# Attention and a quantised feed-forward layer: both phases in one block, with the weight turns and the masks moved

## The diff under test

Both phases become one block. From step 38 on, each step also runs four chunks after its tile stages; the feed-forward buffers lie in attention's buffers and banks. Up to chunk 40 all chunks are turned in one bank, later ones alternate between two. All weight stages move two steps earlier, and the three turns are spread over one odd step; two small operations on weight factors move from VectorE to GpSimd. Half of the masks are built before the first statistics; the third mask is made by ScalarE from the second, and TensorE waits for the masks in its first scores instead of at its start.

```diff
-W_LOAD = 4
-W_MAXIMA = 6
-W_FACTORS = 6
-W_NORM = 6
-W_POWERS = 7
-W_ROUND = 7
-W_BACK2 = 8
-W_CLAMP = 8
-W_TURN0 = 8
-W_TURN1 = 9
-W_TURN2 = 9
+W_LOAD = 2
+W_MAXIMA = 4
+W_FACTORS = 4
+W_NORM = 4
+W_POWERS = 5
+W_ROUND = 5
+W_BACK2 = 6
+W_CLAMP = 6
+W_TURN0 = 7
+W_TURN1 = 7
+W_TURN2 = 7
+CHUNK_STEP = 38
+CHUNK_LAGS = 7
+PER_STEP = 4
+TAIL = (TILES + TURN_H - CHUNK_STEP) * PER_STEP
...
-def steps(stages):
+def steps(stages, chunk_stages):
-    last = max(lag for lag, _ in stages)
-    for step in range(TILES + last):
+    for step in range(CHUNK_STEP + ceil((CHUNKS + CHUNK_LAGS) / PER_STEP)):
         for lag, stage in stages:
             if 0 <= step - lag < TILES:
                 stage(step - lag)
+        first = (step - CHUNK_STEP) * PER_STEP
+        for chunk in range(first, first + PER_STEP):
+            for lag, stage in chunk_stages:
+                if 0 <= chunk - lag < CHUNKS:
+                    stage(chunk - lag)
...
+        banks = s_ps[:, :, :, :].rearrange("p r g c -> p r (g c)")
+        g_ps, u_ps, y_ps = banks[:, 0:2, :], banks[:, 2:4, :], o_ps
+        t_ps = (turn[:, :].bitcast(BF16), turn16)
+        def t_bank(c):
+            return c % 2 if c > TAIL else 0
...
         def _(pe):
             pe.wait_ge(identb_ready, 3)
-            pe.wait_ge(consts_ready, CONSTS)
-            pe.wait_ge(picks_ready, 1)
...
             def scores(n):
                 u = n % 2
+                if n == 0:
+                    pe.wait_ge(consts_ready, CONSTS)
+                    pe.wait_ge(picks_ready, 2)
...
             def turn_weights(n, kind):
-                wait(pe, th_free, hiddens_until(step - 1))
+                wait(pe, th_free, hiddens_until(step if kind == 2 else step - 1))
...
+            def turn_chunk(c):
+                pe.wait_ge(iq_ready, c + 1)
+                wait(pe, iT_ready, c if t_bank(c - 1) == t_bank(c) else c - 1)
...
-            steps([(SCORE, scores), at(W_TURN1, turn_weights, 1), (TURN_Q, turn_q), at(WEIGH, weigh, 0),
-                   at(W_TURN2, turn_weights, 2), (TURN_K, turn_k), (SCORE, turned_scores),
-                   (SCORE, turn_maxima), (SCORE, mask_turned), (SCORE, subtract_maxima),
-                   at(WEIGH, weigh, 1), at(W_TURN0, turn_weights, 0), (TURN_H, turn_hidden)])
+            steps([(SCORE, scores), at(W_TURN0, turn_weights, 0), (TURN_Q, turn_q), at(WEIGH, weigh, 0),
+                   at(W_TURN1, turn_weights, 1), (TURN_K, turn_k), (SCORE, turned_scores),
+                   (SCORE, turn_maxima), (SCORE, mask_turned), (SCORE, subtract_maxima),
+                   (TURN_H, turn_hidden), at(WEIGH, weigh, 1), at(W_TURN2, turn_weights, 2)],
+                  [(0, products), (5, turn_chunk), (6, down)])
...
-            steps([(HIDDEN, hidden), at(W_TURN1, copy_weights, 1), (TURN_Q, copy_q),
-                   (NORMALISE, normalise), at(W_TURN2, copy_weights, 2), (TURN_K, copy_k),
-                   (WIDEN_H, widen), (COPY_VALS, copy_values), (SCORE, copy_maxima), (SCORE, exponentials),
-                   at(W_TURN0, copy_weights, 0), (TURN_H, copy_hidden)])
+            steps([(HIDDEN, hidden), at(W_TURN0, copy_weights, 0), (TURN_Q, copy_q),
+                   (NORMALISE, normalise), at(W_TURN1, copy_weights, 1), (TURN_K, copy_k),
+                   (WIDEN_H, widen), (TURN_K, scale_mask), (SCORE, copy_maxima), (SCORE, exponentials),
+                   (TURN_H, copy_hidden), (COPY_VALS, copy_values), at(W_TURN2, copy_weights, 2)],
+                  [(1, silu), (5, copy_chunk), (3, widen_chunk), (2, factor)])
```

More of the change, by code:

```diff
@@ L25 @@
 from contextlib import ExitStack
+from math import ceil
 import numpy as np
@@ L222, in attention_phase @@
         outputs = o_ps[:, :, 0:HO * HV].rearrange("p o (h e) -> p o h e", e=HV)
+        famax = sb("famax", [P, 2, NB], F32)
+        fpowr = sb("fpowr", [P, 2, NB], I32)
+        finv = sb("finv", [P, 2, NB], I32)
+        ffac = sb("ffac", [P, 3, NB], BF16)
+        rows_pT = pT[:, :, :, :, :].rearrange("p a b g c -> p (a b g c)")
+        sg, inter, y = (rows_pT[:, i * 2 * D:(i + 1) * 2 * D].rearrange("p (s d) -> p s d", d=D)
+                        for i in range(3))
+        rows_qT = qT[:, :, :, :].rearrange("p s g c -> p (s g c)")
+        fzb = rows_qT.bitcast(BF16)[:, 0:2 * D].rearrange("p (s d) -> p s d", d=D)
+        fz8 = rows_qT.bitcast(FP8)[:, 4 * D:7 * D].rearrange("p (s d) -> p s d", d=D)
+        rows_kT = kT[:, :, :, :].rearrange("p s g c -> p (s g c)").bitcast(BF16)
+        iq = rows_kT[:, 0:2 * D].rearrange("p (s d) -> p s d", d=D)
+        iT = rows_kT[:, 2 * D:4 * D].rearrange("p (s d) -> p s d", d=D)
+        banks = s_ps[:, :, :, :].rearrange("p r g c -> p r (g c)")
+        g_ps, u_ps, y_ps = banks[:, 0:2, :], banks[:, 2:4, :], o_ps
+        t_ps = (turn[:, :].bitcast(BF16), turn16)
         ident_in = sem("ident_in")
@@ L279, in attention_phase @@
         wq_ready = sem("wq_ready")
+        gate_ready = sem("gate_ready")
+        up_ready = sem("up_ready")
+        silu_ready = sem("silu_ready")
+        inter_ready = sem("inter_ready")
+        famax_ready = sem("famax_ready")
+        fpowr_ready = sem("fpowr_ready")
+        finv_ready = sem("finv_ready")
+        ffac_ready = sem("ffac_ready")
+        fz_ready = sem("fz_ready")
+        fzb_ready = sem("fzb_ready")
+        fzb_clamped = sem("fzb_clamped")
+        iq_ready = sem("iq_ready")
+        t_ready = sem("t_ready")
+        iT_ready = sem("iT_ready")
+        down_done = sem("down_done")
+        y_free = sem("y_free")
+        out_done = [sem(f"out_done{u}") for u in range(2)]
         TURN_ORDER = ((0, W_TURN0), (1, W_TURN1), (2, W_TURN2))
@@ L287, in turns_until @@
         def turns_until(step):
-            return sum(2 * p + lag <= step for p in range(TILES // 2) for _, lag in TURN_ORDER)
+            return sum(2 * p + lag + (kind == 2) <= step for p in range(TILES // 2)
+                       for kind, lag in TURN_ORDER)
+        def t_bank(c):
+            return c % 2 if c > TAIL else 0
         def hiddens_until(step):
@@ L336, in _, with store @@
             load_ctx(1)
-            steps([(0, load_next_x), (LOAD_CTX, load_next_ctx), (W_LOAD, load_weights)])
+            def store(c):
+                tile, u = c // CH, c // CH % 2
+                if c % CH != CH - 1:
+                    return
+                sp.wait_ge(y_free, tile + 1)
+                sp.dma_start(out_rows[tile * P:(tile + 1) * P, :], y[:, u, :]
+                             ).then_inc(out_done[u], 16)
+            steps([(0, load_next_x), (LOAD_CTX, load_next_ctx), (W_LOAD, load_weights)],
+                  [(0, store)])
+            for u in range(2):
+                sp.wait_ge(out_done[u], 16 * TILES // 2)
         @block.tensor
@@ L453, in turn_hidden, with products @@
                 mm.then_inc(th_ready, 1)
-            steps([(SCORE, scores), at(W_TURN1, turn_weights, 1), (TURN_Q, turn_q), at(WEIGH, weigh, 0),
-                   at(W_TURN2, turn_weights, 2), (TURN_K, turn_k), (SCORE, turned_scores),
+            def products(c):
+                tile, m, s = c // CH, c % CH, c % 2
+                cols = slice(m * D, (m + 1) * D)
+                if c == 0:
+                    pe.wait_ge(tw_free, TILES // 2 * KINDS)
+                    pe.wait_ge(exp_done, TILES * 2)
+                if m == 0:
+                    pe.wait_ge(th_free, tile + 1)
+                wait(pe, inter_ready, c - 1)
+                for w, to, done in ((gateT, g_ps, gate_ready), (upT, u_ps, up_ready)):
+                    for k in range(NK):
+                        mm = nc.tensor.matmul(to[:, s, :], hT[:, tile, k * P:(k + 1) * P],
+                                              w[:, k, cols], start=(k == 0), stop=(k == NK - 1))
+                    mm.then_inc(done, 1)
@@ new lines, in turn_chunk @@
+            def turn_chunk(c):
+                pe.wait_ge(iq_ready, c + 1)
+                wait(pe, iT_ready, c if t_bank(c - 1) == t_bank(c) else c - 1)
+                if c == 0:
+                    pe.wait_ge(n_copied, TILES)
+                if c == TAIL + 1:
+                    pe.wait_ge(th_free, TILES)
+                for k in range(NK):
+                    mm = nc.tensor.transpose(t_ps[t_bank(c)][:, k * P:(k + 1) * P],
+                                             iq[:, c % IQ, k * P:(k + 1) * P], identb[:, :])
+                mm.then_inc(t_ready, 1)
@@ new lines, in down @@
+            def down(c):
+                tile, m = c // CH, c % CH
+                if c == 0:
+                    pe.wait_ge(weighed, TILES)
+                if m == 0:
+                    wait(pe, y_free, tile - 1)
+                pe.wait_ge(iT_ready, c + 1)
+                for k in range(NK):
+                    mm = nc.tensor.matmul(y_ps[:, tile % 2, :], iT[:, c % IT, k * P:(k + 1) * P],
+                                          downT[:, m * NK + k, :], start=(m == 0 and k == 0),
+                                          stop=(m == CH - 1 and k == NK - 1))
```

(202 more changed lines are left out.)

28 lines of the change are left out of this document (9 added, 19 removed).

## The computation

```python
def attention(q, k, v):                          # 16 heads of 32, 128 rows per batch entry
    scores = jnp.where(causal, q @ k.T / sqrt(32), -10000.0)
    return softmax(scores) @ v
def mx(x, mfrac, max_norm):                      # blocks of 32 share a power of two
    scale = exp2(floor(log2(max(abs(block)))) - 2)
    return quantize_elem(block / scale, ebits=2, mfrac, max_norm) * scale
x = x + attention(layernorm(x), ctx, ctx)        # x, ctx: 32 x 128 x 512, float32
h = mx(layernorm(x), 3, 7.5)
inter = silu(h @ mx(w_gate).T) * (h @ mx(w_up).T)     # 2048 wide; weights with mfrac 1, max_norm 6
return x + mx(inter, 3, 7.5) @ mx(w_down).T
```

## The kernel as it stood

| | |
|---|---|
| time, median of three runs | 785.06 us |
| profiled execution: time, span | 790.77 us, 788.8 us |
| TensorE matmul busy | 718.7 us (91%) |
| VectorE, ScalarE, GpSimd busy | 628.0 (80%), 533.9 (68%), 444.3 us (56%) |
| first matmul of the span | 15.47 us |
| load of ScalarE's function table before the first chunk | 1.28 us |

### Profiler output for the unedited kernel

The page is one execution under the profiler, slowest core; times in us unless marked ns, Lnnn a source line. Parts: engine busy times, 40 slices in busy tenths (PEclk is TensorE's granted clock), DMA queues, the critical chain, the costliest instruction groups (busy, mean ns, idle before and its releaser), DMA issues. The chain is left out here.

```text
span 788.8 us, 22751 instructions
## 1 busy us (share of the span) xinstructions
PE 718.7 (91%) x8759; PEld 496.6 (63%) x8800; DVE 628.0 (80%) x1425; ACT 533.9 (68%) x886; POOL 444.3 (56%) x456
## 2 busy tenths in 40 slices
PE   1899999999899988989838999999999999999996
PEld 1788888888888877878813444444444444444443
DVE  2566888888978899798685888888888888888886
ACT  2354656657666675666576777777777777777775
POOL 6276777777867778777752444444444444444442
PEclk9899999979989997999858999999999999999999
DMA  5122223321323320221000000000000000000001
GB/s 176 42 81 81 91 91 96 96 67 59 95 69 96 96 88 23 69 69 56 2 0 1 15 27 23 18 29 27 25 18 28 27 27 15 28 28 28 14 28 41
DMA packets 20987, 39.27 MB, mean 50 GB/s; under 512 B 2320, under 2 KB 2448, under 8 KB 20880
## 3 DMA queue, kind: packets, MB, share of 16 engines
q1 hardware_dynamic: 20880, 37.82, 14.8%
HBM read 29.43 MB, written 8.39 MB: 48 GB/s over the span
## 5 line engine op out<-in xcount | busy, mean ns | idle before, releaser
L957 POOL TENSOR_TENSOR fz<-inter,finv 128x512 fp8e4<-128x512 f32 x128 | 151.6, 1185 | 213.6 <-DVE finv L1006 213.6
L939 ACT ACTIVATE fzb<-fz 128x512 bf16<-128x512 fp8e4 x128 | 144.2, 1126 | 0.0
L428 PE MATMUL o_ps<-vals,pT 128*128 128x33 f32 x1024 | 132.0, 286 | 2.9 <-issue 2.8
L428 PEld LDWEIGHTS o_ps<-vals,pT 128*128 128x128 f32 x1024 | 128.5, 204 | 7.6 <-issue 3.9
L971 DVE TENSOR_TENSOR inter<-sg,u_ps 128x512 f32<-128x512 f32 x128 | 88.0, 688 | 56.3 <-ACT sg L926 50.3
L895 PE MATMUL g_ps<-gateT,hT 128*128 128x512 bf16 x497 | 130.0, 381 | 2.3 <-PEq L165 1.3
L913 PE MATMUL y_ps<-downT,iT 128*128 128x512 bf16 x499 | 130.9, 382 | 0.8 <-issue 0.2
L895 PE MATMUL u_ps<-upT,hT 128*128 128x512 bf16 x499 | 130.1, 380 | 0.7
L946 ACT ACTIVATE iT<-t_ps 128x512 bf16<-128x512 bf16 x128 | 76.4, 597 | 77.9 <-PE t_ps L903 77.9
L686 DVE TENSOR_REDUCE nmax<-s_ps 128x8 f32<-128x1024 f32 x64 | 75.3, 1218 | 28.3 <-PE s_ps L381 28.3
L646 POOL TENSOR_TENSOR wy<-wM,wy 128x512 f32<-128x512 bf16 x48 | 54.6, 1166 | 73.0 <-DVE wM L806 73.0
(11 more groups left out here) (89 smaller groups left out, 1222.3 us busy)
## 6 DMA issues: line engine op xcount, KB each, us to landing
x<-x_dram SPq DMA_DIRECT2D x32, 256.0 KB, 2.7
ctx<-ctx_dram SPq DMA_DIRECT2D x32, 256.0 KB, 2.9
out_dram<-y SPq DMA_DIRECT2D x32, 256.0 KB, 2.0
wraw<-w_gate_dram SPq DMA_DIRECT2D x16, 256.0 KB, 3.4
wraw<-w_up_dram SPq DMA_DIRECT2D x16, 256.0 KB, 3.7
wraw<-w_down_dram SPq DMA_DIRECT2D x16, 256.0 KB, 4.4
ident<-identity_dram SPq DMA_DIRECT2D x1, 64.0 KB, 1.9
```

What stands on the lines that cost most here:

```text
L428: mm = nc.tensor.matmul(outputs[:, head // HO, head % HO, :], pT[:, (n * 2 + half) % HALVES, r, g, :], vals[:, u, head, :], start=True, st ...
L939: nc.scalar.activation(blocks_last(zb[:, s, :]), z8[:, c % 3, :].rearrange("p (b j) -> p j b", b=NB), ACT.Copy).then_inc(zb_ready, 1)
L957: nc.gpsimd.tensor_tensor(z8[:, c % 3, :].rearrange("p (b j) -> p b j", b=NB), inter[:, s, :].rearrange("p (b j) -> p b j", b=NB), inv[:, ...
```

## Expected

TensorE was taken to set the pace to about 394 us, wait on other engines' tail until 419 us, then be 99% busy with feed-forward chunks. Steps 9 + join 12 + start 3 = 24 us off 785 gave 761 us, range 744 to 775.

## Measured

Slower: a run takes 9.2% more time than it did.

The changed kernel takes 858.05 us (median of four runs, 850.0 to 859.26) against 784.64 us for the kernel before, measured with it (four runs, 780.38 to 786.54): a ratio of 1.0922, 95% interval 1.084 to 1.1004. It is slower, by about 73 us, where 24 us less had been forecast.

The account below looks back on a forecast made before the run.

Parts of the forecast that it names:

- 9 us won in the steps: Attention steps: turning weights a step after scaling them, other matmuls between turns, removes most of TensorE's weight waits; 9 us.
- 12 at the join: Between last attention matmuls and first chunk: chunks fill 24.7 us, less 13 us for sharing ScalarE; net 12 us.
- 3 at the start: Kernel start: first matmul earlier than 15.5 us, but VectorE handles first weights before first maxima; 3 us, not 7.
- The two waits it meant to remove: Within the steps: TensorE waiting 8.6 us for the copy of turned gate weights and 5.9 us for scaled weights.
- The wait for the hidden copy: Odd steps: the last turn waits for the hidden copy behind the exponentials, an estimated 0.4 us.
- The price of sharing ScalarE and the queues with the remaining tiles: Shared steps: bursts and in-order queues cost about 1.3 us in each of ten steps, 13 us.
- The estimate of 1.3 us a step: Shared steps: cost of bursts and in-order queues in each of ten steps, about 1.3 us.
- ScalarE without slack: Shared steps: a step asks ScalarE for 11.6 us, as long as TensorE's own 11.6.
- The rival that was named: Shared steps: ScalarE reloads its function table twice each, stalling TensorE 4 us a step; 800 us; chance of slower 0.04.

## Looking back

### Why the prediction was wrong

The prediction was 761 us, from 9 us won in the steps, 12 at the join and 3 at the start; slower had a chance of 0.04. The kernel took 858.05, because the stretch from the first to the last scores grew by 74.9 us.

**The main cause.** The last of three weight turns was moved from the middle of each odd step to its end. VectorE overwrites the buffer that this turn reads (wM) in that same odd step, so it now stands until the step has nearly ended: 89.0 us in 15 waits, none before. Its queue is kept in order, so GpSimd's rounding, the clamp and the scaled attention outputs all come late, and TensorE, waiting for those outputs' bank, stands 41.4 us before the weighing of values from 40 to 380 us (2.8 us before). With a second buffer for the rounded weights, and every instruction in its place, VectorE's wait is gone and the kernel takes 804.8 us; with one buffer and the last turn put back to mid-step it is gone too and the kernel takes 818.8 us. Moving only the last turn to the step's end in the kernel before makes that kernel 854.5 us; there the delay reaches TensorE as a wait for scaled weights. The Trainium skill, page "PSUM — Partial Sum Buffer", section "Engine vs sequencer instructions", says that VectorE's queue is strictly first in, first out. The trace agrees: scaled outputs, which need nothing of the weights, ran at 250.41 us, behind a clamp of weights that had waited for GpSimd and started at 243.91.

**The second cause.** The copy of the values was moved behind the exponentials on ScalarE. The load of the next context waits for it, and the raw weights are loaded behind that in one queue. With two weight buffers VectorE waited 24.1 us for that load, and TensorE still 33.7 us before the weighing; with the values copied early as well, VectorE's wait for the load went, TensorE's fell to 16.5 us, and the kernel took 781.4 us. Early values alone gave 853.1 us, with an interval that overlaps that of the changed kernel: the first cause hid the second.

**The step that failed** is "turning weights a step after scaling them, with other matmuls between the turns, should remove most; ... I count 9 us". It asked whose result a turn waits for, and who copies it, but not who waits to overwrite what the turn reads; the copy of the values was not looked at at all. The two waits it meant to remove did shrink: the one for the copy of turned gate weights from 8.6 us to nothing, the one for scaled weights from 5.9 to 4.6. The wait for the hidden copy that it foresaw at 0.4 us came, 8 times and 4.4 us in sum. But the stretch from first to last scores grew from 359.6 to 434.5 us. With both causes undone (two weight buffers, values copied early) it is 365.4 us:

```profile
L444 PE MATMUL s_ps<-kT,qT x1024: 270/270/523, 13.5 to 378.9; 32*128 32x128 f32 x171
```

That is still not shorter, so the 9 us were wrong even without the two causes. TensorE then still waits 16.5 us before the weighing, where the kernel before waits 2.8; whether the turns' places or the two operations on GpSimd hold it up was not taken apart.

**The join** was sound in mechanism. Chunks filled the gap: the 24.7 us between the last weighing and the first chunk are 0.2 us after the change. The price of sharing ScalarE and the queues with the remaining tiles was put at 13 us; from the first chunk to the end the time grew by 16.8 us. Timeline of the changed kernel, products of the gate in the shared steps:

```profile
484.56 1.89 PE L529 MATMUL s_ps<-gateT,hT 128*128 128x512 bf16 x4 [3.72 <-DVE pT L996]
...
499.45 1.04 PE L529 MATMUL s_ps<-gateT,hT 128*128 128x512 bf16 x4 [1.35 <-DVE pT L996]
...
512.44 1.04 PE L529 MATMUL s_ps<-gateT,hT 128*128 128x512 bf16 x4 [1.34 <-DVE pT L996]
...
526.07 1.04 PE L529 MATMUL s_ps<-gateT,hT 128*128 128x512 bf16 x4 [1.56 <-DVE pT L996]
```

Between the last three of these rows a shared step lasts 13.0 and 13.6 us instead of 4 x 2.89 = 11.6, and in each TensorE stands once for VectorE's product of gate and up. The estimate of 1.3 us a step was near; the first shared steps add a stall of 3.72 us. The prediction had ScalarE without slack. The busy times of PE, PEld, DVE, ACT and POOL (then clock, DMA share, GB/s) show VectorE fuller, 58.28 of 65 us against ScalarE's 53.77; so the limit was not the one named, and that the figure came near is in part luck:

```profile
495.00:560.00 65.00, 58.00 (x334) 28.33 (x340) 58.28 (x153) 53.77 (x95) 29.62 (x27) 1.00 0.05 18
```

With both causes undone, the time from the last scores to the end fell by 24.9 - 17.6 = 7.3 us instead of 12. In the changed kernel it did not fall (16.7 us won, 16.8 lost): there the last scores to the last weighing took 7.8 us longer, which is gone once both causes are.

**The start** gave 6.3 us to the first scores; the 3 us were too few.

**The rival that was named** for slower, reloads of ScalarE's function table in each shared step, did not come: after the start the table is loaded once, for 1.28 us, at 470.84 us, before the first chunk as in the kernel before.

With both causes undone the profiled span is 781.2 us: start -6.1, steps +5.8, last scores to first chunk -24.9, shared part +17.6 against the kernel before, in sum -7.6. Over all runs the difference is smaller: what was meant to win 24 us is worth 0.45% (interval 0.07 to 0.84%), 3.5 us of 785.

### What to carry to other kernels

Before an instruction is moved later, list who waits to overwrite its inputs, not only who waits for its output; with one buffer a consumer put at the end of a step holds up the next producer, and in an in-order queue everything behind it. The same holds for a load queue: a load that waits late delays the unrelated load behind it. When two such waits overlap, undoing one alone can mislead: early values alone gave (1.0922 - 1.0815) x 785 = 8 us, with intervals that overlap, and 21 us once the other wait was gone.

### What the runs showed of the hardware

Half of the loss was not idle time but the same matmuls at a lower clock: from 40 to 380 us the granted clock fell from 0.92 to 0.84 of full speed, where TensorE stood up to 4.0 us at a time, and its busy time over the whole kernel rose by 34.5 us. With the waits of both causes taken away the clock in that stretch is 0.93 again, and busy time is 715.3 us over the whole kernel:

```profile
40.00:380.00 340.00, 310.93 (x6240) 279.73 (x6237) 278.66 (x500) 209.73 (x319) 256.16 (x293) 0.93 0.24 74
```

The other runs fit: with the second buffer alone TensorE is busy in 300.02 of the 340 us at a clock of 0.89, with the last turn put back to mid-step in 299.92 at 0.87, and with early values alone in 289.16 at 0.84.
